# Ranks of consecutive cross-attention instances in a list-scheduled transformer kernel: spaced by ten, or by four

**Trace summary.** One profiled execution on the slowest core, in us unless ns is written; L12 is line 12 of the kernel. 1 busy time (PEld: TensorE's weight loads), 2 busy tenths in 40 slices (PEclk: granted clock), 3 DMA queues, 4 the chain that ended last, 5 costly groups with the idle time before them and its releaser, 6 DMA issues.

```text
span 1158.0 us, 17670 instructions; the slowest of 8 cores (1144.3 to 1158.0 us)
## 1 busy us (share of the span) xinstructions
PE 938.6 (81%) x6385; PEld 507.5 (44%) x6414; DVE 757.5 (65%) x1234; ACT 659.6 (57%) x1252; POOL 118.5 (10%) x341
## 2 busy tenths in 40 slices
PE   5664987468556877777878887998999999999997
PEld 4442865346333332323433332454555455455453
DVE  0353501233788899999778998656666876786870
ACT  0332221244325685765455787885794786787686
POOL 0110001333434000000000000001100000000000
PEclk9956986656755796877666899798897997999898
DMA  3598700653432011102020211034133233214000
GB/s 100 140 174 222 151 18 1 170 133 94 96 102 73 1 38 38 24 15 70 0 81 1 59 38 39 2 71 112 25 80 70 59 71 77 54 43 102 12 2 6
DMA packets 75096, 77.10 MB, mean 67 GB/s; under 512 B 10139, under 2 KB 66651, under 8 KB 72883
## 3 DMA queue, kind: packets, MB, share of 16 engines
q1 hardware_dynamic: 75010, 75.97, 28.0%
HBM read 51.97 MB, written 23.78 MB: 65 GB/s over the span
## 4 chain that ended last, share of the span: by engine, by line
PE 42%; DVE 18%; DMA 7%; ACT 6%; issue 5%; SPq 3%; POOL 1%; another core or an unknown queue 0%; DVEq 0%; ACTq 0%; POOLq 0%
PE net_psum L1041 11%; PE net_psum L1085 11%; PE net_psum L1060 11%; DVE net_rest L1301 6%; DVE net_top_a L1297 5%; DVE net_top_b L1317 4%; ACT net_probs L1209 4%; DMA k_cross<-net_side_parts 3%; PE net_psum L1068 1%; DVE net_partial L1311 1%; PE net_psum L1167 1%; DMA qs_cross<-net_shift_rows_x 1%; PE net_psum L1158 1%; PE net_psum L1144 1%; PE net_psum L1114 1%
## 5 line engine op out<-in xcount | busy, mean ns | idle before, releaser
L1209 ACT ACTIVATE net_probs<-net_psum,net_exp_bias_plain 128x512 f32<-128x512 f32 (+1 forms) x464 | 283.0, 687 | 63.3 <-PE net_psum L1060 61.3
L1311 DVE TENSOR_REDUCE net_partial<-net_psum 128x1 f32<-128x512 f32 (+1 forms) x416 | 253.6, 664 | 70.9 <-PE net_psum L1041 70.0
L1041 PE MATMUL net_psum<-ks_cross,qs_cross 75*128 75x512 bf16 (+1 forms) x768 | 220.1, 376 | 29.8 <-DVE net_rest L1301 24.8
L1060 PE MATMUL net_psum<-qs_cross,ks_cross 75*128 75x256 bf16 (+1 forms) x1248 | 222.0, 290 | 21.9 <-ACT net_probs L1209 13.7
L1085 PE MATMUL net_psum<-net_probs,net_values_x 128*32 128x256 f32 (+1 forms) x2496 | 186.9, 418 | 14.6 <-ACT net_probs L1209 12.9
L1060 PEld LDWEIGHTS net_psum<-qs_cross,ks_cross 75*128 75x128 bf16 (+1 forms) x1248 | 112.7, 103 | 129.0 <-ACT net_probs L1209 64.7
L1209 ACT ACTIVATE net_probs<-net_psum,net_exp_bias_topk 128x512 f32<-128x512 f32 (+1 forms) x208 | 133.8, 685 | 59.7 <-PE net_psum L1068 42.6
L1196 ACT ACTIVATE net_below<-net_psum 128x512 bf16<-128x512 f32 (+1 forms) x208 | 115.6, 596 | 35.6 <-PE net_psum L1060 35.5
L1297 DVE MAX8 net_top_a<-net_psum 128x8 f32<-128x1601 f32 x64 | 116.7, 1824 | 25.7 <-PE net_psum L1041 25.5
L1041 PEld LDWEIGHTS net_psum<-ks_cross,qs_cross 75*128 75x128 bf16 x768 | 68.5, 105 | 118.7 <-DVE net_partial L1311 34.0
L1317 DVE MAX8 net_top_b<-net_rest 128x8 f32<-128x1601 f32 x64 | 116.9, 1826 | 1.7
(11 more groups left out here) (255 smaller groups left out, 960.7 us busy)
## 6 DMA issues: line engine op xcount, KB each, us to landing
ks_cross<-k_cross SPq DMA_DIRECT2D x72, 300.2 KB
net_values_x<-v_cross SPq DMA_DIRECT2D x6, 864.0 KB
k_cross<-net_side_parts SPq DMA_DIRECT2D x24, 192.0 KB
qs_cross<-q_parts SPq DMA_DIRECT2D x24, 150.0 KB, 7.0
v_cross<-net_side_rows SPq DMA_DIRECT2D x24, 144.0 KB
q_parts<-w_mod_sb SPq DMA_DIRECT2D x15, 192.0 KB, 2.2
q_parts<-w_first_sb SPq DMA_DIRECT2D x15, 192.0 KB, 2.3
qs_self<-q_parts SPq DMA_DIRECT2D x16, 150.0 KB, 3.2
```

Source lines behind the costliest of these rows:

```text
L1041: last = pe.matmul(out[:, at:at + c1 - c0], qs[l][g][0:rows_q, h, qt * 128:qt * 128 + 128], ks[l][g][0:rows_q, h, c0:c1], start=True, stop ...
L1060: last = pe.matmul(bank("st", l, n, u)[0:p, i * width:(i + 1) * width], ks[l][g][0:rows_q, h, c * 128:c * 128 + p], qs[l][g][0:rows_q, h, ...
L1209: act.activation(probs[0:p, slot["probs", l, n, c][0], q0:q0 + BANK], bank("st", l, n, u)[0:p, :], ACT.Exp, bias=exp_bias["topk" if kind = ...
L1311: dve.tensor_reduce(out, psum[:, first_bank, 0:k * width].rearrange("p (k n) -> p k n", k=k), AX.X, ALU.max, negate=True).then_inc(s_free[ ...
```

**Starting point.**

- time, median of 3 runs: 1164.04 us (1159.78 to 1164.05)
- profiled execution, its own time: 1159.9 us
- span of the profiled core (the slowest of 8): 1158.0 us
- spans of the eight cores: 1144.3 to 1158.0 us
- TensorE busy: 938.6 us (81%)
- VectorE busy: 757.5 us (65%)
- ScalarE busy: 659.6 us (57%)
- chain that ended last: TensorE 42%, VectorE 18%, DMA 7%, ScalarE 6%
- mean granted TensorE clock, this core: 0.812

**Reference program.**

```python
def cross(h, ctx, w_q, b_q, w_kv, b_kv, w_co, b_co, topk):
    q = (h @ w_q + b_q).reshape(B, 256, 16, 8)
    k, v = split((ctx @ w_kv + b_kv).reshape(B, 1601, 2, 16, 8))
    scores = einsum('bqhd,bkhd->bhqk', q, k) / sqrt(8)
    if topk:                                  # second block only
        scores, index = top_k(scores, 16)
        v = gathered by index
    o = softmax(scores) @ v
    return o @ w_co + b_co

x = x + mixture(x, cond, ctx)
x = x + g1 * window_attention(ln_mod(x));  x = x + g2 * cross(ln_mod(x), ctx, topk=True);  x = x + g3 * swiglu(ln_mod(x))
x = x + g4 * self_attention(ln_mod(x));    x = x + cross(ln(x), ctx, topk=False);          x = x + g5 * gelu_mlp(ln_mod(x))
x = x + cross(ada_ln(x), ada_ln(ctx), topk=False)
```

**Change tried.** The base rank of a cross-attention instance `a` goes from `10 * a` to `QUADS * a`, with `QUADS` four groups. Inside an instance the fills of group `g` have ranks from `base + g - 1.45` to `base + g - 0.45`, the units of group `g` from `base + g` to `base + g + 1`, and the weighted sums `base + g - 2`. With a step of four the fills of the next instance's group 0 so get ranks 2.55 to 3.55 above the present base, among those of the present group 3 (3 to 4), as between groups of one instance. Seven task lengths of the planner are lowered as well. What each instruction does stays as it is; only the order on each engine, and the banks and buffers that go with it, can change.

```diff
     def attend(lane, a, ready):
         l, (b, layer, kind) = lane.lane, lane.instances[a]
-        base = -1000 + 10 * (0 if layer == 0 else 3) + b + 5 if l == "s" else 10 * a
+        base = -1000 + 10 * (0 if layer == 0 else 3) + b + 5 if l == "s" else QUADS * a
...
-                    add("PE", ("fill", l, n, i), 0.23 if kind == "cross" else 0.5, after, rank,
+                    add("PE", ("fill", l, n, i), 0.22 if kind == "cross" else 0.5, after, rank,
...
-                    add("DVE", ("red", l, n, i), 0.67 if whole or kind != "cross" else 0.4, [(("fill", l, n, i), 0.15)] + free, rank,
+                    add("DVE", ("red", l, n, i), 0.56 if whole or kind != "cross" else 0.35, [(("fill", l, n, i), 0.15)] + free, rank,
...
-                add("PE", ("st", l, n, u), 0.24 if l == "x" else 0.4, after, rank, ("unit" if l == "x" else one, ("st", l, n, u)))
+                add("PE", ("st", l, n, u), 0.22 if l == "x" else 0.4, after, rank, ("unit" if l == "x" else one, ("st", l, n, u)))
...
-                    add("ACT", ("below", l, n, u), 0.63, ready_at + ([(("below", l, *earlier), 0)] if earlier else []), rank)
-                    add("PE", ("mask", l, n, u), 0.24,
+                    add("ACT", ("below", l, n, u), 0.54, ready_at + ([(("below", l, *earlier), 0)] if earlier else []), rank)
+                    add("PE", ("mask", l, n, u), 0.22,
...
-                add("ACT", ("exp", l, n, u), 0.66, ready_at, rank, ("probs", ("probs", l, n, c)) if first else None, [("st", l, n, u)])
+                add("ACT", ("exp", l, n, u), 0.56, ready_at, rank, ("probs", ("probs", l, n, c)) if first else None, [("st", l, n, u)])
...
-                add("PE", ("pv", l, n, k), 1.15 if len(pair) == 2 else 0.65, after, base + g - 2 if l == "x" else base, takes,
+                add("PE", ("pv", l, n, k), 1.0 if len(pair) == 2 else 0.6, after, base + g - 2 if l == "x" else base, takes,
                     [("probs", l, n, c) for c in pair])
```

**Forecast.** ScalarE and TensorE were taken as both nearly full in steady state, with the plain seams breaking this. Of 5 us a seam 1.5 were given back; 3.5 us at three seams, 10.5 us, gave 1153 us, range 1139 to 1168.

**After the run.** The changed kernel took 1221.5 us (median of six executions, 1204.1 to 1234.9) where the kernel before took 1164.05 (median of six, 1159.8 to 1176.8).

What follows compares the result with a forecast made beforehand.

Steps and rivals of the forecast that it cites:

- The new lengths change the order elsewhere: Outside the plain cross-attention seams: lowered task lengths shift the order, priced at zero with several us either way.
- The seams inside the top-k stage are unchanged: Between instances of the top-k stage: no change in time, because VectorE is full there.
- About a dozen of the next instance's 26 score fills are left over at a plain seam: Between plain-softmax cross attentions: moving a dozen fills at 0.22 us into the last group lengthens it by 2.6 us.
- The next instance's exponentials can start as soon as the last group ends: At a plain seam on ScalarE, idle 7.07 and 2.65 us before: group 0's exponentials start when the last group ends.
- The gap at a plain seam shrinks from 15.0 to about 10 us: Between last and next instance's first weighted sum: 15.0 us shrinks to about 10, as the values' transfer stays.
- 1.5 of the 5 us are given back at each seam: At three plain seams: TensorE's useful work in the old gap costs 1.5 us, leaving 3.5 each, 10.5 us total.
- The strongest way to the other side: At plain seams: values planned at 6 us take some 10; three 3 us TensorE stalls give 1173 us; slower 0.17.

Runs made afterwards that it cites:

- the mixed orders: Four kernels together: the one before, it with base rank 4a only, the changed one with ScalarE's two lengths restored or second VectorE pass 1.2; full tiles 6.2 us.

**Why the prediction was wrong.**

A gain of 1% was forecast, from 1164 to 1153 us, within 1139 to 1168; the changed kernel took 1221.5 us, and 3.45% more than the kernel before in the executions that are compared (1204.1 and 1207.0 us).

**The main cause is the lowered task lengths of the planner, by the order that they give TensorE in the top-k stage, and the clock at which that order then runs.** With the lengths alone the kernel took 1199.3 us, a ratio of 1.038; with the new ranks alone 1165.5 us, 1.003. Of the lengths it is in the main the two of ScalarE: with these two put back the changed kernel took 1170.2 us (1.010), and with only these two lowered the kernel before took 1213.5 us (1.043), though of that loss only 15 us lay in the first top-k instance and 17 in the last three plain ones. In the first top-k instance of the changed kernel VectorE was busy 128.1 of 160 us where it had been 151.1, TensorE's mean granted clock was 0.63 in place of 0.80, and the instance ended 31 us later. A tile there is the scores for one set of rows and VectorE's three passes over them. Tiles at the full clock of 2.4 GHz are about as short in both kernels, 5.67 and 5.60 us, but there were 6 of them against 44; 46 of 81 tiles ran at or near the lower level of 1.2 GHz, against 20 of 99, and wholly at that level a tile with four units' scores and a weighted sum took 7.6 us, more than VectorE's 5.6. With all lengths as low, but one VectorE length of the planner moved from 1.85 to 1.2 us so that the order came out mixed again, the first instance ended at 536.2 us in place of 563.3 (532.2 before), and the kernel took 1181.8 us (1.013).

Point by point:

- *The new lengths change the order elsewhere, priced at zero with several us either way.* This is the step that failed, with some 3.8% of the time. The lengths are the planner's only knowledge of the chip, and a planner that thinks ScalarE can do the comparison and exponential of four units in 4.4 us in place of 5.2 lays a group's units more densely: four and a weighted sum between two fills, the sum last.
- *The seams inside the top-k stage are unchanged, because VectorE is full there.* It was full only as long as each fill came in time. An engine that is full before a change of the order of another one isn't so by right; the reading of its share said nothing about how much delay of a fill it would bear.
- *About a dozen of the next instance's 26 score fills are left over at a plain seam, and moving them lengthens the last group by 2.6 us.* Misread: in the order of the kernel before 21 of the 26 stood ahead of the last weighted sum at the last seam, and its trace shows the five others right behind it, at 1063.43 to 1065.5 us. At the 0.22 us that was reckoned for each they are 1.1 us.
- *The next instance's exponentials can start as soon as the last group ends.* They did, but after eight of them ScalarE stood idle for 7.8 us, since TensorE stood at a weighted sum that had no values yet.
- *The gap at a plain seam shrinks from 15.0 to about 10 us, set by the transfer of the values.* Right: 10.4 us at the last seam.
- *1.5 of the 5 us are given back at each seam, so three seams bring 10.5 us.* Wrong in size: all of it was given back. With ranks alone the ratio was 1.003, not 0.991. TensorE stood still 3 to 5 us for the values, since the planner reckons them there after 6 us, and at the last seam of core 6 then ran at 1.2 GHz for about 12 us; half of that, an estimated 6 us, is lost as well. Where the planner was told 10 us, TensorE had work to fill the wait, kept 2.4 GHz at nearly all of these seams, and the kernel took 1142.6 us, 1.9% less than before. So the mechanism of the ranks was right, and one wrong number in the planner hid it. That the gain is twice the forecast owes something to what was not forecast: the kernel before had itself spent 10 to 21 of the 30 us from each of these seams at 1.2 GHz.
- *The strongest way to the other side, a stall on the values and a restart at the lower clock, 1173 us.* The stall came as described and cancelled the gain of the ranks; with the ranks alone the kernel took 1165.5 us, so it is not the main part of the loss.

The Trainium skill (TensorE: Matmul & The Clock Gate, "HAM oscillation — how this bites in real kernels") describes a wait for a DMA between short stretches of matmuls, after which each stretch begins at half clock. The trace agrees: with the ranks alone a wait of 3.11 us was followed by 32 matmuls in 3.64 us at a granted clock of 0.50, where 48 took 2.80 us at 1.00 behind a wait of 0.54. The same page ("A second HAM failure mode: psum-queue depth-cycling") tells of short idle times between groups of matmuls that make the clock swing. The top-k stage shows such a swing: in the changed kernel the clock came back to over 0.95 in 6 tiles and was lower again in the next one all six times, where in the kernel before it stayed in 25 of 43. That the idle times are what makes it fall is not shown: TensorE was busy 4.6 of the 5.67 us of such a full tile, and 4.5 of the 5.59 us of one in the kernel before.

Open is what exactly in the order keeps TensorE at the lower clock. Near-empty tiles between the groups are not it alone, since the kernel with ScalarE's lengths put back has them too and was busy 153.9 of 160 us on VectorE. The slow order has the weighted sum right ahead of the fill, and at a like mean clock (0.70 to 0.80) its full tiles took 7.2 us against 6.2 in the mixed orders, so the order costs time beside the clock; no run moved the sum alone, and none kept the banks that the planner hands out with the order as they were. When only ScalarE's lengths were lowered the plain instances grew as well; there 15 of the next group's 26 fills stood behind the last weighted sum in place of 5, and the gap at the last seam was 20.7 us in place of 15.0, but no run changed that alone either.

**What to carry to other kernels.**

Where a model decides the order at build time, its task lengths are part of the kernel: change one kind at a time, time it, and compare the orders that come out, before the effect of a rank is judged. A length nearer to the measured one (two comparisons in a row took 1.08 us in the trace of the kernel before, so 0.54 us fits better than 0.63) isn't safer if the slack in the old one kept the queues mixed; a transfer that is reckoned too short puts its consumer ahead of work that could have run in the wait. On TensorE a stall was followed here by time at the lower clock: with 3 to 5 us of waiting the second and third plain instance took 98.5 and 97.9 us, without it 88.6 and 88.8, some 9 us less.

**What was not expected of the hardware.**

The order of the same instructions decided at what clock TensorE spent a 150 us stretch: a mean of 0.61 over the top-k tiles of the changed kernel, 0.83 before, and 0.79 with ScalarE's lengths alone lowered. At the lower level TensorE itself became the limit of a full tile (busy 7.5 of 7.6 us), so that it looked busier (131.7 of 160 us against 124.8) with fewer matmuls done (643 against 763).
